# A transformer block on eight cores: new orders of the steps on four engines, maxima of tiles 2 and 3 turned in two groups, column biases loaded from ScalarE's queue

## The diff under test

Five things are changed together.

- The step lists of all four engines are new, with new banks. The first copies of queries and keys (qk0) are shared out differently: before, VectorE made six of the eight and ScalarE two; after, VectorE makes two and ScalarE six.
- The maxima of tiles 2 and 3 are transposed and added in two groups of heads per tile instead of four (TURNS). A step of "exp" now waits only for the latest add that it needs.
- The load of the column biases is issued by ScalarE ahead of its first work, not by SyncE behind the loads of x and w_qk.
- Waits on TensorE, ScalarE and VectorE that an earlier step of the same engine has already met are left out.
- Some of the mixing work moves: diff1, mixk1 and diff2 to GpSimd; mixk0, mixr0 and mixr3 to VectorE.

```diff
 PE_STEPS = """
-    warm0.0-7 hT0@0 warm1.0-1 hT1@1 warm2.0-1 qk0.1@2 qk0.2@3 qk0.3@4 hT2@5 qk0.0@6
-    max1.7@7|max1.4@0|max1.5@1|max1.6@3 max0.1@4|max0.2@2|max0.3@5|max0.0@6 qk1.0@3 qk1.3@7 qk1.2@4 v0@3
-    max3.2@2|max1.3@7|max1.1@1|max1.0@4 max3.1@6|max2.3@0|max1.2@3 turn1.1@5 qk1.1@7 turn0.0@4 v1@5 turn1.0@1
-    max2.15@7|max2.2@0|exp0.0@3 max2.6@4|max2.5@2|exp1.0@1 max2.7@7|max3.10@3|exp1.1@0
-    max3.4@5|exp0.2@6|exp0.3@1|exp0.1@2 max2.8@7|max3.6@0|exp1.3@4 max2.4@3|max3.15@6|exp1.2@5|exp1.5@2
-    max3.7@7|max2.13@1|exp1.4@4|exp1.6@0 max2.0@3|max2.1@2|max2.10@6|exp1.7@5 max2.12@1 max2.11@4|max3.12@7|max2.9@0
-    max3.13@2|max3.0@5|max2.14@3|max3.3@6 pv1.0@1 pv0.0@0 pv1.1 pv0.1 pv1.2 pv0.2 turn2.3@4 turn2.0@3 turn2.1@7
-    turn2.2@5 turn3.0@6 pv1.3 pv0.3 max3.8@4|max3.5@7|exp2.3@5|exp2.6@3 max3.11@6|max3.9@1|exp2.2@0|exp3.0@2
-    heads0.0@5 turn3.1@7 exp3.1@3|exp2.11@4|exp2.8@2 heads1.0@6 attnT0@0 max3.14@1|exp2.0@5|exp3.5@2|exp2.7@7
-    exp3.7@3|exp2.5@6|exp2.10@0 turn3.2@4 proj0@2 attnT1@1 exp2.4@7|exp3.3@5|exp2.1@4|exp3.10@3
-    exp3.11@0|exp3.2@2|exp3.4@6|exp2.9@1 proj1@7 turn3.3@4 pv2.0@0 exp3.6@2|exp3.13@3|exp3.15@4|exp3.12@6
-    exp3.9@7|exp3.14@1|exp3.8@5 pv2.1 pv3.0@2 pv2.2 pv3.1 pv2.3 pv3.2 yT1@6 heads2.0@1 yT0@4 pv3.3@5 heads3.0@7
-    attnT2@0 heads3.1 k1@3 proj2@6 attnT3@4 k0@1 proj3@2 w1@5 yT2@0 r0@7 r1@3 w0@6 yT3@4 k2@2 r2@0 k3@1 w2@4 r3@2
-    w3.1@3 w3@7"""
+    warm0.0-7 hT0@0 warm1.0-1 hT1@1 warm2.0-1 qk0.3@2 qk0.1@3 qk0.0@4 qk0.2@5 max1.6@6|max1.5@7|max1.4@0|max1.7@1
+    hT2@2 max0.2@3|max0.1@4|max0.0@5|max0.3@7 qk1.3@2 qk1.0@1 qk1.1@6 turn1.1@7 qk1.2@0
+    max2.12@2|max1.3@4|max1.1@6|max1.2@3 turn0.0@5 v0@0 max3.6@7|max1.0@1|exp1.7@3|exp1.5@5
+    max3.4@4|exp0.2@2|exp0.1@0 max2.3@6|max2.14@3|max2.4@1 max3.11@5|exp1.6@7 max3.3@2|max3.2@4|max3.13@0|exp0.0@3
+    max2.2@6|max3.5@7|max3.8@1 turn1.0@5 v1@3 max2.8@2|max2.13@7|exp0.3@5|exp1.2@0 max2.9@6|max2.7@3|exp1.4@4
+    max2.1@1|max2.6@5|exp1.0@2 max2.11@0|max2.10@7|exp1.1@4 max3.14@6|max3.1@5|max3.12@2|exp1.3@1
+    max3.7@0|max3.9@4|max3.0@7 max2.0@3|max2.5@1|max2.15@5 pv1.0@2 pv0.0@7 pv1.1 pv0.1 pv1.2 pv0.2 pv1.3 pv0.3
+    turn2.0@3 turn2.1@1 turn3.0@4 heads1.0@5 exp2.3@0|exp2.1@2|exp2.2@6|exp2.0@7 max3.10@3|exp2.11@1|exp2.8@4
+    attnT1@5 heads0.0@2 max3.15@0|exp2.5@6|exp2.10@3|exp2.4@5 exp2.7@7|exp3.5@2|exp3.0@1 attnT0@4 turn3.1@0 proj1@3
+    exp3.4@6|exp2.6@5|exp2.9@0|exp3.3@4 exp3.2@1|exp3.11@3|exp3.12@2 proj0@7 yT1@6 exp3.1@5|exp3.14@2|exp3.7@4
+    exp3.6@7|exp3.13@3|exp3.15@6 pv2.0@0 exp3.8@5|exp3.9@4|exp3.10@6 yT0@1 pv2.1 pv3.0@7 pv2.2 pv3.1 pv2.3 pv3.2
+    heads2.0@3 pv3.3@1 heads3.0@6 attnT2@5 heads3.1 k1@2 proj2@4 attnT3@0 r1@7 k0@3 proj3@1 yT2@5 r0@6 w1@2 w0@4
+    yT3@0 k2@3 r2@1 k3@5 w2@7 r3@0 w3@2 w3.1@6"""
 ACT_STEPS = """
-    hT0 hT1 qk0.6-7 hT2 qk1.0-1 qk1.6-7 qk1.4-5 v0 qk1.2-3 exp0.0 v1 exp1.0-1 exp0.2 exp0.1 exp0.3 exp1.3 exp1.5
-    exp1.2 exp1.4 exp1.6-7 heads1.0 heads0.0 exp2.3 exp2.6 exp3.0 exp2.2 exp2.8 exp3.1 attnT0 exp2.11 exp3.5 exp2.7
-    ...
-    exp3.14-15 exp3.8-9 heads2.0 exp3.13 yT1 yT0 heads3.0-1 attnT2 relu1 sq1 attnT3 yT2 relu0 sq0 yT3 relu2 r1 sq2
-    r0 relu3 r2 sq3 r3"""
+    hT0 hT1 qk0.6-7 qk0.2-5 hT2 qk1.6-7 qk1.2-5 qk1.0-1 v0 exp1.7 exp1.5 exp0.2 exp0.1 exp1.6 exp0.0 v1 exp0.3
+    exp1.2 exp1.4 exp1.0-1 exp1.3 heads1.0 heads0.0 exp2.1 exp2.3 exp2.2 attnT1 exp2.0 exp2.11 exp2.8 exp2.10 exp2.5
+    ...
+    exp3.6 exp3.13 yT0 exp3.10 exp3.8 exp3.14 exp3.9 heads2.0 heads3.0-1 attnT2 relu1 attnT3 relu0 sq1 yT2 sq0 r1
+    yT3 r0 relu2 r2 sq2 relu3 sq3 r3"""
 DVE_STEPS = """
-    lnh0 lnh1 h0 h1 lnh2 h2 rows0 qk0.4-5 qk0.2-3 qk0.0-1 max1.6-7 max0.1-2 max1.5 max0.0 max1.4 max0.3 max1.3
-    ...
-    max3.0 max3.3 add2.3 add2.1-2 add2.0 add3.0 max3.13 max3.5 max3.8 max3.11 max3.9 norm0 add3.1 norm1 max3.14
-    add3.2 lny0 add3.3 lny1 y0 y1 norm2 diff1 mixk1 diff0 norm3 lny2 y2 lny3 diff2 y3 mixk2 diff3 mixk3 out1.0
-    out0.0 out2.0 out3.1 out3.0"""
+    lnh0 lnh1 h0 h1 rows0 lnh2 h2 qk0.0-1 max1.5 max1.7 max1.6 max0.3 max1.4 max0.1-2 max0.0 add1.1 max1.2 add0.0
+    ...
+    max2.15 max3.7 max3.14 add2.0-1 add3.0 norm1 max3.10 norm0 max3.15 add3.1 lny1 y1 lny0 y0 diff0 mixk0 norm2
+    norm3 lny2 mixr0 y2 lny3 mixk2 y3 out1.0 diff3 mixk3 out0.0 mixr3 out2.0 out3.0-1"""
 POOL_STEPS = """
-    rsh0 rsh1 focus0 rsh2 causal0 xb0 v0 v1 xb1 mask0.1 mask0.0 mask1.0 mask1.3 mask0.3 mask1.1-2 mask0.2 mask2.0-2
-    mask3.0-1 mask2.3 rsy1 mask3.2 rsy0 mask3.3 mixk0 mixr0 rsy2 mixr1 rsy3 mixr2 mixr3"""
+    causal0 rsh0 rsh1 rsh2 xb1 focus0 v0 mask0.2 mask1.3 mask0.0 mask1.2 mask1.0-1 mask0.1 mask0.3 v1 xb0 mask2.0
+    rsy1 mask2.1 mask2.3 rsy0 mask2.2 mask3.0-3 diff1 mixk1 mixr1 rsy2 diff2 rsy3 mixr2"""
...
-    TURNS = [1, 2, 4, 4]
+    TURNS = [1, 2, 2, 2]
...
-            sp.dma_start(columns_sb[:], columns).then_inc(columns_loaded, 16)
...
+            qk_by = {qk_by_act: 0, qk_by_dve: 0}
+
+            def qk_ready(f, side, g):
+
+                one_of = ("qk", f, (side * NF + g // 2) * 2 + g % 2)
+                by, place = (qk_by_act, on_act[one_of]) if one_of in on_act else (qk_by_dve, on_dve[one_of])
+                if place > qk_by[by]:
+                    qk_by[by] = place
+                    pe.wait_ge(by, place)
...
                 if n == 0:
-                    for r in range(TURNS[t]):
-                        if any(g in turn_groups(t, r) for g, kt in exp_blocks(t, c)):
-                            pe.wait_ge(shifted, on_dve["add", t, r])
+                    last = max(on_dve["add", t, r] for r in range(TURNS[t])
+                               if any(g in turn_groups(t, r) for g, kt in exp_blocks(t, c)))
+                    if last > shifts[-1]:
+                        shifts.append(last)
+                        pe.wait_ge(shifted, last)
...
                 if step == "turn":
-                    pe.wait_ge(neg_max_zeroed, 1)
+                    if on_pe[step, t, c] == 1:
+                        pe.wait_ge(neg_max_zeroed, 1)
...
         def _(act):
+            act.dma_start(columns_sb[:], columns).then_inc(columns_loaded, 16)
             act.wait_ge(zeroed, 1)
...
                     dve.wait_ge(max_ps, on_pe["max", t, c])
-                    dve.wait_ge(causal_ready, 1)
-                    dve.wait_ge(neg_max_zeroed, 1)
+                    if on_dve[step, t, c] == 1:
+                        dve.wait_ge(causal_ready, 1)
+                        dve.wait_ge(neg_max_zeroed, 1)
```

More of the change, by code:

```diff
@@ L22 @@
-    exp3.11@0|exp3.2@2|exp3.4@6|exp2.9@1 proj1@7 turn3.3@4 pv2.0@0 exp3.6@2|exp3.13@3|exp3.15@4|exp3.12@6
-    exp3.9@7|exp3.14@1|exp3.8@5 pv2.1 pv3.0@2 pv2.2 pv3.1 pv2.3 pv3.2 yT1@6 heads2.0@1 yT0@4 pv3.3@5 heads3.0@7
-    attnT2@0 heads3.1 k1@3 proj2@6 attnT3@4 k0@1 proj3@2 w1@5 yT2@0 r0@7 r1@3 w0@6 yT3@4 k2@2 r2@0 k3@1 w2@4 r3@2
-    w3.1@3 w3@7"""
-ACT_STEPS = """
-    hT0 hT1 qk0.6-7 hT2 qk1.0-1 qk1.6-7 qk1.4-5 v0 qk1.2-3 exp0.0 v1 exp1.0-1 exp0.2 exp0.1 exp0.3 exp1.3 exp1.5
-    exp1.2 exp1.4 exp1.6-7 heads1.0 heads0.0 exp2.3 exp2.6 exp3.0 exp2.2 exp2.8 exp3.1 attnT0 exp2.11 exp3.5 exp2.7
-    exp2.0 exp3.7 exp2.10 exp2.5 attnT1 exp2.4 exp2.1 exp3.11 exp3.2 exp3.10 exp3.4 exp2.9 exp3.3 exp3.6 exp3.12
-    exp3.14-15 exp3.8-9 heads2.0 exp3.13 yT1 yT0 heads3.0-1 attnT2 relu1 sq1 attnT3 yT2 relu0 sq0 yT3 relu2 r1 sq2
-    r0 relu3 r2 sq3 r3"""
@@ L32 @@
-DVE_STEPS = """
-    lnh0 lnh1 h0 h1 lnh2 h2 rows0 qk0.4-5 qk0.2-3 qk0.0-1 max1.6-7 max0.1-2 max1.5 max0.0 max1.4 max0.3 max1.3
-    max1.0 add1.1 max1.1 max2.3 max1.2 add0.0 max3.2 add1.0 max2.15 max2.2 max3.1 max2.5 max2.7 max2.6 max3.10
-    max3.4 max2.8 max3.6 max2.4 max3.15 max2.13 max3.7 max2.1 max2.0 max2.10 max2.12 max2.9 max2.11 max2.14 max3.12
-    max3.0 max3.3 add2.3 add2.1-2 add2.0 add3.0 max3.13 max3.5 max3.8 max3.11 max3.9 norm0 add3.1 norm1 max3.14
-    add3.2 lny0 add3.3 lny1 y0 y1 norm2 diff1 mixk1 diff0 norm3 lny2 y2 lny3 diff2 y3 mixk2 diff3 mixk3 out1.0
-    out0.0 out2.0 out3.1 out3.0"""
+    warm0.0-7 hT0@0 warm1.0-1 hT1@1 warm2.0-1 qk0.3@2 qk0.1@3 qk0.0@4 qk0.2@5 max1.6@6|max1.5@7|max1.4@0|max1.7@1
@@ new lines @@
+    heads2.0@3 pv3.3@1 heads3.0@6 attnT2@5 heads3.1 k1@2 proj2@4 attnT3@0 r1@7 k0@3 proj3@1 yT2@5 r0@6 w1@2 w0@4
+    yT3@0 k2@3 r2@1 k3@5 w2@7 r3@0 w3@2 w3.1@6"""
+ACT_STEPS = """
+    hT0 hT1 qk0.6-7 qk0.2-5 hT2 qk1.6-7 qk1.2-5 qk1.0-1 v0 exp1.7 exp1.5 exp0.2 exp0.1 exp1.6 exp0.0 v1 exp0.3
+    exp1.2 exp1.4 exp1.0-1 exp1.3 heads1.0 heads0.0 exp2.1 exp2.3 exp2.2 attnT1 exp2.0 exp2.11 exp2.8 exp2.10 exp2.5
+    exp2.4 attnT0 exp3.0 exp3.5 exp2.7 exp3.4 exp2.6 exp3.12 exp3.3 exp3.11 yT1 exp2.9 exp3.1 exp3.7 exp3.15 exp3.2
+    exp3.6 exp3.13 yT0 exp3.10 exp3.8 exp3.14 exp3.9 heads2.0 heads3.0-1 attnT2 relu1 attnT3 relu0 sq1 yT2 sq0 r1
+    yT3 r0 relu2 r2 sq2 relu3 sq3 r3"""
@@ new lines @@
+DVE_STEPS = """
+    lnh0 lnh1 h0 h1 rows0 lnh2 h2 qk0.0-1 max1.5 max1.7 max1.6 max0.3 max1.4 max0.1-2 max0.0 add1.1 max1.2 add0.0
```

(25 more changed lines are left out.)

## What the kernel has to compute

```python
def attn(h):                       # h = layernorm(x)
    q, k, v = split(h @ c_attn_w + c_attn_b)              # 16 heads of 16
    scores = q @ k.T / sqrt(16), causal
    p = softmax(scores)            # heads 0, 1, 2: keys of one third weighted 1.6, normalised again
    return (p @ v) @ c_proj_w + c_proj_b

def ffn(y):                        # y = layernorm(x)
    prev = y shifted by one token
    xr, xk = mu_r * y + (1 - mu_r) * prev, mu_k * y + (1 - mu_k) * prev
    return sigmoid(xr @ W_r.T) * (square(relu(xk @ W_k.T)) @ W_v.T)

x = x + attn(layernorm(x))
x = x + ffn(layernorm(x))
```

## Baseline

| | us |
|---|---|
| median of 3 executions | 84.07 (83.78 to 84.5) |
| the profiled execution, device time | 84.6 |
| its span on the slowest core (core 1) | 82.9 |
| spans of the eight cores | 80.4 to 82.9 |
| TensorE busy | 76.6 |
| VectorE busy | 56.3 |
| ScalarE busy | 38.8 |
| GpSimd busy | 29.3 |

### Its profile

How to read it: one execution, slowest core, us unless ns; L and a number is a source line. 1 busy time by engine, 2 the same in 40 slices (tenths; PEclk the granted TensorE clock), 3 DMA queues, 4 the chain that set the end, 5 groups by cost and what they waited for, 6 DMA issues and landing times.

```text
span 82.9 us, 2690 instructions; the slowest of 8 cores (80.4 to 82.9 us)
## 1 busy us (share of the span) xinstructions
PE 76.6 (92%) x980; PEld 66.8 (81%) x980; DVE 56.3 (68%) x211; ACT 38.8 (47%) x82; POOL 29.3 (35%) x62
## 2 busy tenths in 40 slices
PE   1979999999999999999999999999999999979940
PEld 1959887688778899995989897979997997867930
DVE  3857646489879999999988864241033946799750
ACT  6102007009704078780048689999818450515410
POOL 5237660000070048538500000148643298654000
PEclk9999999999999999999999999999999999999998
DMA  0997970000000000000000000000000000000132
GB/s 13 178 283 183 323 280 9 0 8 4 0 0 0 0 8 4 0 4 8 0 0 12 0 0 8 0 0 8 0 8 0 0 8 0 0 0 0 65 129 63
DMA packets 2701, 3.33 MB, mean 40 GB/s; under 512 B 384, under 2 KB 2304, under 8 KB 2688
## 3 DMA queue, kind: packets, MB, share of 16 engines
q1 hardware_dynamic: 2688, 3.15, 13.4%
HBM read 2.63 MB, written 0.52 MB: 38 GB/s over the span
## 4 chain that ended last, share of the span: by engine, by line
PE 84%; DVE 5%; DMA 4%; issue 1%; ACT 1%; SPq 0%; DVEq 0%
PE psum L374 17%; PE psum L362 16%; PE psum L443 11%; PE psum L411 10%; PE psum L467 4%; DMA x_sb<-x 4%; PE psum L421 4%; PE psum L484 4%; PE psum L493 3%; PE psum L502 3%; PE psum L452 3%; PE psum L431 3%; PE psum L394 2%; DVE mixed_in L672 2%; PE psum L402 2%; PE psum L475 1%
## 5 line engine op out<-in xcount | busy, mean ns | idle before, releaser
L635 DVE CUSTOM_DVE_ANT_0 masked_scores<-psum,causal 128x384 bf16<-128x384 f32 (+3 forms) x64 | 27.0, 486 | 3.7 <-PE psum L362 3.6
L533 ACT ACTIVATE probs<-psum 128x512 f32<-128x512 f32 x40 | 21.2, 604 | 5.7 <-PE psum L374 5.6
L362 PE MATMUL psum<-qk 32*128 32x128 f32 (+3 forms) x128 | 20.4, 454 | 0.2
L374 PE MATMUL psum<-qk 32*128 32x128 f32 x320 | 19.2, 281 | 0.0
L374 PEld LDWEIGHTS psum<-qk 32*128 32x128 f32 x320 | 17.4, 186 | 0.5 <-issue 0.5
L764 POOL TENSOR_SCALAR_AFFINE_SELECT probs<-probs 128x512 f32<-128x512 f32 x16 | 9.8, 635 | 19.8 <-ACT probs L533 19.7
L362 PEld LDWEIGHTS psum<-qk 32*128 32x128 f32 x128 | 11.6, 184 | 2.2 <-issue 1.6
L520 ACT ACTIVATE qk<-psum,columns_sb,own 128x256 f32<-128x256 f32 x10 | 4.9, 564 | 11.5 <-PE psum L411 11.5
L443 PE MATMUL psum<-probs,values 128*32 128x128 f32 x320 | 9.8, 274 | 0.0
L443 PEld LDWEIGHTS psum<-probs,values 128*32 128x32 f32 x320 | 8.4, 110 | 1.6 <-POOL probs L764 1.3
L583 DVE TENSOR_SCALAR h_sb<-x_sb,mv,rstd 128x256 f32<-128x256 f32 x8 | 4.0, 515 | 7.1 <-POOL rstd L690 7.1
(11 more groups left out here) (69 smaller groups left out, 95.1 us busy)
## 6 DMA issues: line engine op xcount, KB each, us to landing
wmix_sb<-w_mix SPq DMA_DIRECT2D x1, 768.0 KB, 7.8
wqk_sb<-w_qk SPq DMA_DIRECT2D x2, 256.0 KB, 5.2
out<-out_sb SPq DMA_DIRECT2D x3, 128.0 KB, 1.9
x_sb<-x SPq DMA_DIRECT2D x2, 128.0 KB, 2.8
x_sb<-x SPq DMA_DIRECT2D x1, 256.0 KB, 4.2
wv_sb<-w_v SPq DMA_DIRECT2D x1, 256.0 KB, 6.5
wproj_sb<-w_proj SPq DMA_DIRECT2D x1, 256.0 KB, 6.4
bv_sb<-b_v SPq DMA_DIRECT2D x1, 128.0 KB, 6.4
```

The source lines that it names most:

```text
L362: return pe.matmul(ps[:, n * w:(n + 1) * w], qk_by_group[row_group(j), 0, g, tile(t)], qk_by_group[row_group(j), 1, g, 0:w], start=True, s ...
L374: return pe.matmul(ps[:, tile(n)], qk_by_group[row_group(j), 1, g, tile(kt)], qk_by_group[row_group(j), 0, g, tile(t)], start=True, stop=True)
L533: act.activation(probs[:, t % 2, first:first + S], bank_of(step, t, c)[:], ACT.Exp, scale=SCALE)\
L635: dve.tensor_tensor_reduce(masked_scores[:, done % 4, 0:w], bank_of(step, t, c)[:, e * w:(e + 1) * w], causal[:, S - w:S], -1.0, -NEVER, A ...
```

## A guess before measuring

VectorE's maxima were taken to set the pace before tile 2's exponentials, then ScalarE, then a tail of short matmuls. 84.07 - 1.6 + 1.8 - 0.9 - 0.7 = 82.7 us; with ScalarE slack 82.5 us, range 81.2 to 84.1.

## On the chip

New time over old: 1.070, so slower.

| | before | after |
|---|---|---|
| median | 84.44 us (83.78 to 84.75, 5 executions) | 90.53 us (89.94 to 90.85, 5 executions) |
| ratio to before | | 1.070, 95% interval 1.064 to 1.076 |
| profiled execution, device time | 84.6 us | 90.53 us |
| spans of the cores | 80.4 to 82.9 us | four cores 77.8 to 78.9 us, four cores 87.9 to 88.2 us |

What follows compares the result with a forecast made beforehand.

Steps and rivals of the forecast that it cites:

- VectorE's maxima start 1.3 us earlier.: Start of tile 1's maxima: multiplying both halves of those heads first lets their copies finish at about 12 us, gaining 1.3 us.
- Repeated waits that are already met are worth next to nothing.: Waits left out on the engines: claimed to gain next to nothing, with no figure in the sum.
- Three more maxima of tile 3 ahead of tile 2's turn give back 1.8 us.: Before tile 2's exponentials: fourteen instead of eleven maxima of tile 3 precede its first turn, costing 1.8 us.
- 0.9 us in the exponential stage and 0.7 us in the tail.: Exponentials meet fewer maxima and y transposes leave the tail, 0.9 us; earlier mixk2 and mixr3 off GpSimd, 0.7 us.
- The mechanism forecast for the tail: Tail: mixk2 computed while the reciprocal root runs, mixr3 off GpSimd so less stands beside mixk3; 0.7 us less.
- the matmuls stay the same in number and size: Whole kernel, TensorE: the change leaves the matmuls' number and size alone; the sum gives this no term.
- path to slower: ScalarE's six first copies eat the earlier start while three extra maxima still precede tile 2: 85.2 us; slower had chance 0.08.

## Afterwards

### Why the prediction was wrong: the clock, and then the size of three terms

The prediction was 82.5 us (81.2 to 84.1), with a chance of 0.08 for slower. Measured were 90.53 us against 84.44, a ratio of 1.070.

**The main cause.** TensorE's granted clock fell from 1.00 to 0.81 at about 12.5 us, on two or four of the eight cores, and stayed there to the end. Such cores, called fallen here, were there in all five executions of the changed kernel. The slowest core sets the time: in the profiled execution the four cores with the fallen clock took 87.9 to 88.2 us and the four others 77.8 to 78.9 us, so the clock costs 9.6 us by the means (88.05 less 78.4), and the rest of the change gains 3.3 us (81.7 less 78.4, the means of the cores before and of the undisturbed cores after). 81.7 - 3.3 + 9.6 = 88.0.

**What in the change does it.** The new order of the first four products of queries and keys, qk0.3, qk0.1, qk0.0, qk0.2 instead of qk0.1, qk0.2, qk0.3, qk0.0. The changed kernel and five others with a new order (two products of the first-landed half of w_qk first) had fallen cores in 33 of 35 executions; four kernels with the old order and new parts of the rest had them in 4 of 22, and the kernel before in 6 of 34. Put alone into the old lists without repeated waits, the new order took 89.95 us and had fallen cores in 8 of 8 executions, where the same kernel without it took 82.27 us and had them in 1 of 4. That one ran on another chip; on the chip of the 8 of 8, kernels with the old order had fallen cores in 7 of 19 executions (the kernel before in 4 of 11, the old order with new shares of the copies in 3 of 8). The other candidates went one by one. With the repeated waits put back into the changed kernel it still took 92.22 us (5 of 5); with the largest load held back until after the first scores 89.6 us (3 of 4); with the transposes of h put back between the third and the fourth product 90.22 us (6 of 7); with the old shares of the copies 89.87 us (6 of 6).

**How the order does it is less certain.** What TensorE does before the clock falls is this: in the changed kernel 16 full-array matmuls run for 3.7 us without a pause (on seven of the eight cores of the profiled execution), and the packed scores follow directly. With the new order alone a run of 12 in 2.8 us, then four transposes and four more matmuls, was enough. In the old order the second product needs the half of w_qk that lands last, and on four to seven cores of a profiled execution TensorE stood for 0.2 to 1.2 us between the products. That fits the profiled executions taken as wholes, but no run puts such a pause into the new order by itself. Nor do the runs separate it from what else the order changes: with the new order alone the first scores also come 0.5 us earlier (mean 11.64 for 12.18 us). The order as the cause is measured; the pause as the reason is not shown. It isn't a matter of one core either. Core 1 of the changed kernel ran the same unbroken sequence as cores 3 and 4, within 0.05 us of their times, and kept the full clock, where theirs fell. In the old kernel without repeated waits four cores ran twelve matmuls without a pause and kept it. With the repeated waits put back into the changed kernel, one core paused for 0.3 us and fell.

The Trainium skill, TensorE: Matmul & The Clock Gate, Part 1 (The HAM clock gate), describes besides the two levels 1.2 and 2.4 GHz a peak-current limiter that takes TensorE to 13/16 of 2.4 GHz, which is 1.95 GHz. 13/16 is 0.8125, and the 0.81 of these traces agrees with it. The page also has it take a whole die at a time; here the measurement differs, as cores fell in pairs, such as 2 to 5, half of each die. The page calls the limiter dependent on the data; no run here shows that.

**The steps of the prediction, at full clock.** These can be read on core 1, before and after, since it kept its clock in both. VectorE's first addition of tile 2 and its last instruction, before:

```profile
41.56 1.10 DVE L643 TENSOR_TENSOR qk<-psum,qk 128x128 f32<-128x128 f32 x5
...
80.14 0.29 DVE L684 SCALAR_TENSOR_TENSOR out_sb<-gated,x_sb 128x128 f32<-128x128 f32 x1
```

and after:

```profile
40.33 1.08 DVE L654 TENSOR_TENSOR qk<-psum,qk 128x256 f32<-128x256 f32 x3
...
75.91 0.29 DVE L695 SCALAR_TENSOR_TENSOR out_sb<-gated,x_sb 128x128 f32<-128x128 f32 x1
```

- "VectorE's maxima start 1.3 us earlier." On core 1 they start 3.0 us earlier (12.78 us for 15.76), but core 1 was the latest core before: its products began at 8.68 us, those of the others at 6.8 to 8.0. Over all cores they do start 1.3 us earlier (mean 12.98 for 14.26 us), but that the size fits is luck. The first scores, where the prediction had its gain, come only 0.5 us earlier (mean 11.66 for 12.12 us). The other 0.8 us is a shorter gap from the first scores to the first maximum (1.3 us for 2.14). Leaving the waits out of the old kernel shortens it to 1.4 us, and so do the new lists with the waits kept in.
- "Repeated waits that are already met are worth next to nothing." This was wrong by the most: left out of the old kernel alone they bring 2.3 us (79.4 for 81.7 us, means of the cores), and put back into the new one they cost 2.2 us (80.6 for 78.4). Most of it arises before tile 2's first addition, where VectorE waits for scores: in the new kernel it idles 2.5 us of that stretch with them and 0.9 us without. I infer that a wait between the first matmuls of interleaved steps holds up those that could run beside the first one; no run moves such waits alone.
- "Three more maxima of tile 3 ahead of tile 2's turn give back 1.8 us." From the first maximum to the first addition of tile 2 it took 25.80 us before (15.76 to 41.56) and 27.55 us after (12.78 to 40.33), 1.75 us more. That looks right, but two errors cancel. The waits left out take 1.1 us from this stretch in the old kernel (24.70 us without them); between the two kernels without repeated waits it grows by 2.85 us, and between the two with them by 3.6 (25.8 to 29.4 us). The term was too small by 1 us or more.
- "0.9 us in the exponential stage and 0.7 us in the tail." From that addition to VectorE's last instruction it took 38.9 us before (to 80.43) and 35.9 us after (to 76.20), 3.0 us less for the 1.6 forecast. The waits have only 0.3 to 0.4 us of that, so this term was too small as well. The mechanism forecast for the tail is there: the mix of tile 3 takes 0.61 us on VectorE for 1.57.

At full clock, then, the gain of 3.3 us is made up of 2.2 to 2.3 us from the waits, forecast at nothing, and about 1 us from everything else (79.4 to 78.4 us without repeated waits, 81.7 to 80.6 with them), forecast at 1.6. The forecast of 82.5 us was above what the change does when the clock holds: 80.28 us in the one execution with the largest load held back that kept it, and about 81.2 us as an estimate from the slowest undisturbed core (78.9 us, and 2.3 us from the span to the device time as in 90.53 less 88.2).

**The step that failed.** The prediction says that the matmuls stay the same in number and size, and its sum lets them cost the same: it has no term for the clock, and neither has its path to slower. The clock of 1.00 was taken over from the kernel before without a reason. In its place the runs show 0.81 from about 12.5 us on, worth 9.6 us on the slowest cores. The path to slower that was named, ScalarE's six first copies, was not the one that came: with the old shares of the copies the time stayed at 89.87 us.

### What to carry to other kernels

Look at the clock and the span of every core before anything else: a slower kernel whose undisturbed cores are faster than before has lost clock, not order. A reordering of the first dense TensorE work can cost far more than it gains: here the new order of four products brought the undisturbed cores 0.5 us (means 78.9 for 79.4 us) and the kernel 7.7 us of loss (89.95 for 82.27). Compare the clocks over several executions, and try the order of the first products alone. Leave out waits that are already met: here they were worth 2.2 to 2.3 us of 82. And compare a term of a sum between kernels that differ in that term alone: a stretch that came out 1.75 us longer for the 1.8 forecast was two errors that cancelled.

### What the runs showed of the hardware that was not expected

- A granted clock of 0.81, between the two levels of 1.2 and 2.4 GHz, that comes from one half microsecond to the next and then stays for the remaining 75 us of the execution, on two, four, six or all eight cores, in pairs. Which cores fall changes from execution to execution of the same kernel.
- At 0.81 the profile's busy share doesn't tell: TensorE reads 20.00 of 20 us busy at 194 matmuls as at 280. The matmul of 128 columns in the exponential stage had a median of 270 ns at full clock and 303 ns at 0.81.
- A core at 0.81 lost 9.6 us of 78.4: 3.4 us between the first maximum and tile 2's first addition (30.9 us for 27.55), 6.2 us behind it (42.1 us for 35.9). As an estimate, 66 us of pure TensorE work at 0.81 would have lost 15; that the stages paced by VectorE and ScalarE took up the rest is inferred.
- With a 768 KB load held back until after the first scores, cores fell all the same (3 of 4 executions, mean clock 0.84).
- A clock of 0.50 after a wait: with two banks exchanged in one of the kernels, TensorE stood for 2.1 to 2.2 us before twelve full-array matmuls, on all eight cores. On three of them the clock then went to 0.50, the level of 1.2 GHz, for about 3 us. The twelve took 4.2 to 4.5 us there for 2.8, and VectorE's stretch to tile 2's first addition grew by 1.4 to 1.7 us.
